# Another order of the recurrent matmuls on TensorE and of the state writes on VectorE

**Profile.** The page is one execution under the profiler, slowest core; times in us unless marked ns, Lnnn a source line. Parts: engine busy times, 40 slices in busy tenths (PEclk is TensorE's granted clock), DMA queues, the critical chain, the costliest instruction groups (busy, mean ns, idle before and its releaser), DMA issues. The chain is left out here.

```text
span 3571.3 us, 122686 instructions
## 1 busy us (share of the span) xinstructions
PE 2845.4 (80%) x44164; PEld 2032.0 (57%) x44164; DVE 2064.7 (58%) x10857; ACT 1154.8 (32%) x5313; POOL 999.1 (28%) x1406
## 2 busy tenths in 40 slices
PE   8798677777777777777576697469997978997985
PEld 6555577777777777777433333245554644554653
DVE  4476666666666666666554544225654554654562
ACT  0133344444444444444222233101114631112651
POOL 0265000000000000000073000017863527882530
PEclk9899555555555555555598655786777986876997
DMA  0233000000000000000052000003321223331210
GB/s 11 85 103 91 1 0 0 0 0 0 0 0 0 0 0 0 0 0 0 18 161 80 18 0 12 23 28 88 91 77 37 61 62 90 92 91 29 60 42 8
DMA packets 121110, 130.09 MB, mean 36 GB/s; under 512 B 74403, under 2 KB 93015, under 8 KB 120551
## 3 DMA queue, kind: packets, MB, share of 16 engines
q0 software_dynamic: 87040, 87.83, 9.2%
q1 hardware_dynamic: 31714, 37.24, 3.5%
q10 hardware_dynamic: 2306, 4.41, 0.3%
HBM read 124.83 MB, written 3.84 MB: 36 GB/s over the span
## 5 line engine op out<-in xcount | busy, mean ns | idle before, releaser
L673 PE MATMUL lstm_ps_b<-lstm_h_hi,lstm_w_rec 128*128 128x1 f16 x7584 | 390.5, 167 | 285.8 <-DVE lstm_h_hi L774 285.8
L673 PEld LDWEIGHTS lstm_ps_b<-lstm_h_hi,lstm_w_rec 128*128 128x128 f16 x7584 | 300.2, 105 | 337.7 <-DVE lstm_h_hi L774 337.7
L819 POOL TENSOR_TENSOR l_h_all<-lstm_o_scaled,lstm_tanh_c 128x2 f32 x632 | 124.5, 197 | 1276.7 <-DVE lstm_h_hi L774 1276.7
L763 DVE SCALAR_TENSOR_TENSOR lstm_terms_a<-lstm_acted_a 128x4 f32<-128x4 f32 x632 | 103.3, 164 | 403.4 <-ACT lstm_acted_a L725 403.4
L673 PE MATMUL lstm_ps_a<-lstm_h_hi,lstm_w_rec 128*128 128x1 f16 x7584 | 334.4, 167 | 0.0
L725 ACT ACTIVATE lstm_acted_a<-lstm_ps_a 128x6 f32<-128x6 f32 x632 | 111.2, 176 | 653.6 <-PE lstm_ps_a L681 653.6
L673 PEld LDWEIGHTS lstm_ps_a<-lstm_h_hi,lstm_w_rec 128*128 128x128 f16 x7584 | 295.9, 105 | 0.0
L1698 POOL DMA_INDIRECT mess_rows<-table,mess_index x170 | 215.6, 1268 | 249.2 <-DVE mess_index L1786 233.8
L778 DVE SCALAR_TENSOR_TENSOR lstm_h_lo<-lstm_tanh_c,lstm_o_scaled,lstm_h_hi 128x1 f16<-128x1 f32 x1264 | 274.5, 217 | 0.0
L1409 POOL DMA_INDIRECT scores_left<-table,scores_index x170 | 210.8, 1240 | 190.6 <-DVE scores_index L1497 151.0
L1411 POOL DMA_INDIRECT scores_right<-table_r,scores_index x170 | 209.7, 1234 | 51.8 <-issue 37.8
(11 more groups left out here) (375 smaller groups left out, 8151.8 us busy)
## 6 DMA issues: line engine op xcount, KB each, us to landing
gin_attr<-edge_attr SPq DMA_DIRECT2D x85, 125.0 KB
sums_dst_row<-dst_row SPq DMA_DIRECT2D x17, 312.5 KB, 3.5
sums_prev_row<-prev_row SPq DMA_DIRECT2D x17, 312.5 KB, 4.4
scores_attr<-small_attr_t SPq DMA_DIRECT2D x170, 15.6 KB, 2.6
scores_left<-table,scores_index POOLq DMA_INDIRECT x170, 4.2
scores_right<-table_r,scores_index POOLq DMA_INDIRECT x170, 3.9
mess_rows<-table,mess_index POOLq DMA_INDIRECT x170, 4.1
sums_rows<-x_table,sums_index POOLq DMA_INDIRECT x85
```

Of the source, the lines that this page charges most:

```text
L673: ins = pe.matmul(out[:, at:at + 1], w_rec[:, k, part, m:m + P], h_hi[:, before, k:k + 1], start=False, stop=False, skip_group_check=True)
L763: return dve.scalar_tensor_tensor(out=terms[:], in0=acted[:, 0:2, :], scalar=1.0, in1=acted[:, 2:4, :], op0=ALU.add, op1=ALU.mult)
L819: pool.tensor_tensor(mem.h_all[:, :, bass.ds(t + u, 1)].rearrange("p k one -> p (k one)"), o_scaled[:, u, 0:3:2], tanh_c[:, u, 0:3:2], ALU ...
```

**Timings so far.**

| what | value |
|---|---|
| time, median of 3 runs | 3565.09 us (3564.47 to 3567.78) |
| the profiled execution, its own time | 3573.11 us |
| the profiled execution, its span | 3571.3 us |
| busy in the span: PE, DVE, ACT | 2845.4, 2064.7, 1154.8 us |
| 500 to 1500 us, all in the loop: steps | 466 |
| 900 to 1100 us of the loop: PE, DVE, ACT busy | 157.88, 136.83, 86.44 us of 200 |
| 500 to 1500 us: granted clock of TensorE | 0.50 |
| 500 to 1500 us: ACT waits for A's gates | 465.6 us |
| 500 to 1500 us: DVE waits for A's tanh | 296.8 us |
| 500 to 1500 us: PE waits for the state's high part | 210.6 us |

**Reference program.**

```python
def lstm_unbatched(x, Wih, Whh, bih, bhh):
    xW = x @ Wih.T + (bih + bhh)
    def step(carry, xt):
        h, c = carry
        gates = xt + h @ Whh.T
        i, f, g, o = jnp.split(gates, 4)
        c = jax.nn.sigmoid(f) * c + jax.nn.sigmoid(i) * jnp.tanh(g)
        h = jax.nn.sigmoid(o) * jnp.tanh(c)
        return ((h, c), h)
    _, hs = jax.lax.scan(step, init, xW)
    return hs
...
h = jax.nn.relu(agg @ W_gcn.T + b_gcn)
z = lstm_unbatched(h, Wih_e, Whh_e, bih_e, bhh_e)
out = lstm_unbatched(z, Wih_d, Whh_d, bih_d, bhh_d)
```

**Modification.** On TensorE, by step: A's six matmuls with A's high part come first and B's six behind them; A's three with A's low part stand ahead of z's four; B's three with A's low part go ahead of the wait for B's low part, which puts them in front of the last three of A; the o gates take half B's state (k = 1) before half A's (k = 0). On VectorE, B's high part is formed ahead of A's low part. The number of instructions is the same. The constant APART is read by nothing in the diff.

```diff
+APART = 8
...
                     pe.wait_ge(a_hi, t + u + 1)
+                    by_hi(a, 0, 0)
                     by_hi(b, 1, 0)
-                    by_hi(a, 0, 0)
                     pe.wait_ge(b_hi, t + u + 1)
                     by_hi(a, 0, 1)
+                    pe.wait_ge(a_lo, t + u + 1)
+                    by_lo(a, 0, 0)
                     pe.wait_ge(z_ready, t + u + 1)
                     for gate in range(3):
                         pe.matmul(a[:, ZAT + gate * BL + s:ZAT + gate * BL + s + 1], w_in[:, 3 * gate + 2, :], z_in[:, u:u + 1],
                                   start=False, stop=False, skip_group_check=True)
                     pe.matmul(oa[:, ZAT + s:ZAT + s + 1], w_in[:, 11, :], z_in[:, u:u + 1],
                               start=False, stop=False, skip_group_check=True)
-                    pe.wait_ge(a_lo, t + u + 1)
-                    by_lo(a, 0, 0)
+                    by_lo(b, 1, 0)
                     pe.wait_ge(b_lo, t + u + 1)
                     by_lo(a, 0, 1).then_inc(a_ready, 1)
                     by_lo(b, 1, 1)
-                    by_lo(b, 1, 0)
                     by_hi(b, 1, 1).then_inc(b_ready, 1)
-                    for k in range(KF):
+                    for k in (1, 0):
                         by_hi(oa, 0, k, O)
                         last = by_lo(oa, 0, k, O)
                     last.then_inc(oa_ready, 1)
-                    for k in range(KF):
+                    for k in (1, 0):
                         by_hi(ob, 1, k, O)
                         last = by_lo(ob, 1, k, O)
                     last.then_inc(ob_ready, 1)
...
-                    dve.wait_ge(a_hi, n + 1)
-                    state_lo(h_lo[:, even, 0:1], a, h_hi[:, even, 0:1]).then_inc(a_lo, 1)
                     dve.wait_ge(ob_scaled, n)
                     dve.wait_ge(b_tanh_c, n)
                     state(h_hi[:, even, 1:2], b).then_inc(b_hi, 1)
+                    dve.wait_ge(a_hi, n + 1)
+                    state_lo(h_lo[:, even, 0:1], a, h_hi[:, even, 0:1]).then_inc(a_lo, 1)
                     dve.wait_ge(z_split, n)
                     state_lo(z_column, z, z_hi[:]).then_inc(z_ready, 1)
```

**Outcome.** The kernel needs nearly the same time, 0.31% more.

The changed kernel takes 3572.01 us (median of 11 runs, 3565.30 to 3588.48), the kernel before 3561.94 us (11 runs, 3556.89 to 3576.58): a ratio of 1.0031, with a 95% interval from 1.0016 to 1.0046. It is slower by 10 us, or 0.3%, where 3532 us was forecast.

What follows compares the result with a forecast made beforehand. The prediction took a ring of latencies through A's high part, TensorE's matmuls, tanh and cell work as the bound: 0.055 us saved over 632 steps is 35 us, less a little for VectorE, giving 3532 us, 8 in 10 between 3519 and 3556.

Steps and rivals of the forecast that it cites:

- The stall in front of A's matmuls with B's high part goes: On TensorE, 0.07 us of waiting for B's high part should vanish, as its write moves up to 0.13 us earlier.
- Three more matmuls against the saved stall: Up to A's gates, 0.08 us of added matmuls against 0.07 saved: that branch stays, or ends 0.01 us later.
- The low parts should cost none: On TensorE, the low parts, now needed later than they are written, should add no stall.
- The end of the ring hangs on the o branch: A's high part waits for the scaled output; o branch 0.07 us earlier, tanh 0.01 later, both meet some 0.055 us sooner.
- the 35 us forecast: Saving over the loop: the step's end some 0.055 us sooner, over 632 steps, before a little off for VectorE.
- The sentence on how it could end slower: If the stall stays, three extra matmuls use up the tanh branch's slack: about 0.02 us a step, 3578 us; slower: 0.08.

**Why the prediction was wrong.**

**What the change did.** It made the loop of 632 steps 13.2 us longer (1356.6 to 1369.8 us between the first and the last of A's gate tanhs, the ScalarE instructions that open a step), and the kernel 10 us (3561.94 to 3572.01 us). Two things make up the 13.2 us. About 8 us is a wait for z's column: VectorE now writes it behind B's high part and A's low part, 0.053 us later after A's gate tanh (medians 1.645 against 1.592 us), and TensorE stands for it in front of z's matmuls. This is shown: with z's column put first on both engines the loop fell from 1369.8 to 1362.0 us and the mean of z's matmuls from 169 to 165 ns. The other 5 us is a trade that doesn't quite pay: three more matmuls in front of A's gates, 0.08 us, for a stall of about 0.07 us. In the kernel with z first no stall is left, and A's gates are still released 0.848 us after the first matmul, against 0.839 before; 0.009 us in 632 steps is 5.7 us, and the loop of that kernel is 5.4 us longer than before. The gain that was to outweigh this didn't come, for the reason in the third point below.

**The stall in front of A's matmuls with B's high part goes: right.** It was 0.07 us and is 0. But it went for a reason that I hadn't seen. I took the VectorE order as enough. With that order alone, TensorE as before, B's high part gained only 0.05 us, as it then waited for B's tanh, and the kernel took 3612.27 us. It comes 0.13 us earlier only because TensorE also moved three of B's matmuls forward, so that B's gates, and B's tanh, come 0.08 us sooner after A's.

**Three more matmuls against the saved stall, "stays, or ends 0.01 later": right for the chain through A's high part,** where the kernel with z first shows 0.009 us. With the wait for z it is 0.024 us (0.863 against 0.839). "The low parts should cost none" held for the low parts; z's column, which moved back with them, I didn't price, and it cost the 8 us.

**The end of the ring hangs on the o branch: this step failed, and with it all of the gain.** I read that A's high part starts 0.05 us behind the scaled output (VectorE's scaling of the o gate) and 0.11 us behind A's tanh, and took the later one for the cause, with a hand-over of about 0.05 us for both. In the changed kernel the scaled output starts 0.08 us sooner after A's gate tanh (0.605 against 0.684 us), as forecast, and A's high part stays where it was, at 0.906 against 0.908 us. So the tanh bound it, with a hand-over of 0.102 us from the tanh's end in both kernels. The trace of the kernel before already showed which of the two it was: in one step of eight A's tanh ends 0.073 us later (0.879 against 0.806 us) and the scaled output doesn't move (it ends at 0.855 against 0.854), and A's high part starts 0.074 us later (0.982 against 0.908). Such a step of the kernel before, A's gate tanh, A's tanh, the scaled output and A's high part:

```profile
1015.94 0.18 ACT L725 ACTIVATE lstm_acted_a<-lstm_ps_a 128x6 f32<-128x6 f32 x1 [0.99 <-PE lstm_ps_a L681]
...
1016.62 0.20 ACT L733 ACTIVATE lstm_tanh_c<-lstm_acted_a 128x2 f32<-128x2 f32 x1
1016.62 0.17 DVE L771 TENSOR_SCALAR lstm_o_scaled<-lstm_acted_oa 128x2 f32<-128x2 f32 x1
...
1016.92 0.16 DVE L774 TENSOR_TENSOR lstm_h_hi<-lstm_o_scaled,lstm_tanh_c 128x1 f16<-128x1 f32 x1
```

The traces also show what the 0.102 us consists of. A's high part has two waits, one for VectorE's own scaled output and one for ScalarE's tanh, and the one written second stands on an EVENT_SEMAPHORE instruction in front of it, which takes 0.021 us, counts as no busy time and is not in the timeline. Medians, in us:

| | its producer's end to EVENT_SEMAPHORE | EVENT_SEMAPHORE to A's high part, start to start | together |
|---|---|---|---|
| before, and changed: tanh written second | 0.036 | 0.066 | 0.102 |
| changed, waits swapped: scaled output written second | 0.038 | 0.066 | 0.104 |

A wait written first has a much shorter hand-over: with the waits swapped, in the one step of eight where the tanh ends late enough to bind, A's high part starts 0.033 us after it, and VectorE instructions with a single wait on ScalarE start 0.032 us after theirs. With the waits swapped A's high part follows the scaled output in the other steps (0.774 + 0.104 = 0.878 us after A's gate tanh), so that the swap is what turns the earlier o branch into time: 0.033 us a step on average. By the same numbers the swap in the kernel before, where the scaled output ends at 0.854 us, would put A's high part at 0.958 us, 0.05 later than it was; that is an estimate, and no run tried it. The Trainium skill says in Perfetto Trace Analysis, section Identifying Dependency Chains, that an instruction which waits on several engines may have EventSemaphore instructions put in front of it that carry the other conditions. The trace agrees, with the 0.036 and 0.066 us above.

Thus of the 35 us forecast, 0.055 us a step, nothing came: the branch that was made shorter wasn't the one that ends last. The sentence on how it could end slower had the right shape, the three matmuls with nothing gained at the end of the ring and 0.02 us a step, but gave as its reason that the stall would stay. That its 0.02 us is near the 0.021 us measured is luck: the stall went, and over half of the 0.021 us is the wait for z's column.

**The halves of the change.** VectorE's new order alone gave 3612.27 us, TensorE's alone 3612.0 us, both 3572.01 us, and both without the three moved matmuls of B 3578.48 us. With both orders and the two waits swapped the kernel took 3568.06 us, with z's column first 3567.04 us, and with both of these 3546.91 us, 0.39% less than before (ratio 0.9961, 0.9948 to 0.9974): the order of the change pays once both chains that it leaves tied are shortened together. No run took the order of the o gates, or of the first twelve matmuls, by itself.

**What to carry to other kernels.**

In a loop of short dependent steps, an instruction that starts shortly behind two producers is bound by either; don't give the later producer the credit before its hand-over is compared with others in the trace, and look for steps in which one of the two comes late alone. If an instruction has two waits, see which of them stands on an instruction of its own, and write the one that ends last first (here that hand-over was 0.03 us instead of 0.10). When an in-order engine gets a new order, list what moves back as well as what moves forward (here z's column), and check each against the place where its consumer now stands. When two chains end together, price a change to one by the other's slack, and expect the gains to show only when both are shortened.

**What the runs showed of the hardware.**

- Of two waits in front of one VectorE instruction, the one written second stands on an EVENT_SEMAPHORE instruction, and its hand-over is 0.102 us from a ScalarE tanh and 0.104 us from VectorE's own scaled output; the one written first took 0.033 us from the tanh. The EVENT_SEMAPHORE is not in the busy rows.
- A step in four of the changed kernel had z's column written 0.05 us earlier (start at 1.380 instead of 1.429 us after A's gate tanh). In the instruction list of the loop, the others have a register instruction (ALU_OP, 0.040 us) between B's high part and A's low part, at the line of the wait for A's high part, and this one has none. A's low part starts 0.119 us after B's high part with it and 0.077 without. It isn't in the busy rows, and in the kernel before A's low part started at 1.176 and 1.175 us in steps with and without it.
- TensorE issues a matmul of one column with its own 128x128 weights every 0.027 us at a granted clock of 0.50, although each weight load is recorded with 104 ns and each matmul with 165 ns. A stall shorter than that appears as a longer record of the next matmul (up to 188 ns), and not as idle time.
